# Offsets for seven images at a time, clamped by VectorE in their own stage, and far rows as nested branches

**Profile.** One profiled execution on the slowest core, in us unless ns is written; L12 is line 12 of the kernel. 1 busy time (PEld: TensorE's weight loads), 2 busy tenths in 40 slices (PEclk: granted clock), 3 DMA queues, 4 the chain that ended last, 5 costly groups with the idle time before them and its releaser, 6 DMA issues. The chain is left out here.

```text
span 4581.2 us, 80559 instructions
## 1 busy us (share of the span) xinstructions
PE 3673.3 (80%) x31993; PEld 1530.3 (33%) x31993; DVE 3305.6 (72%) x4227; ACT 1333.8 (29%) x2243; POOL 1655.3 (36%) x1023
## 2 busy tenths in 40 slices
PE   4989898989898989999999999999999764253113
PEld 2434343333333333333333333333333221121000
DVE  3959595959595969696868686878686713988644
ACT  1323232222222222323232223232323213254128
POOL 2626261616161626252525353534342104132000
PEclk9999999999999999999999999999999865677555
DMA  2020202020202020202020202121212144000119
GB/s 52 23 52 22 52 21 53 21 52 21 52 22 52 23 52 22 54 20 54 20 54 20 54 21 54 26 50 27 43 18 41 27 91 122 7 21 14 42 44 374
DMA packets 102741, 216.51 MB, mean 47 GB/s; under 512 B 46488, under 2 KB 83864, under 8 KB 94712
## 3 DMA queue, kind: packets, MB, share of 16 engines
q1 hardware_dynamic: 88600, 172.04, 14.3%
q10 hardware_dynamic: 13728, 38.97, 5.5%
HBM read 72.61 MB, written 60.87 MB: 29 GB/s over the span
## 5 line engine op out<-in xcount | busy, mean ns | idle before, releaser
L1046 DVE TENSOR_TENSOR prods<-pb,windows 128x896 f32<-128x896 f32 x1792 | 1834.7, 1082 | 124.7 <-PE pb L1281 115.6
L1303 PE MATMUL po<-prods,w 64*64 64x448 f32 x14784 | 1749.5, 543 | 12.1 <-ACT taken L776 7.4
L1281 PE MATMUL pb<-parts,sel_p 64*64 64x448 bf16 x7168 | 794.3, 370 | 59.4 <-DVE prods L1046 55.9
L1303 PEld LDWEIGHTS po<-prods,w 64*64 64x64 f32 x14784 | 643.3, 134 | 334.6 <-issue 143.8
L640 POOL TENSOR_SCALAR x_bin<-x_in,bin_s,bin_t 64x784 bf16<-64x784 f32 x240 | 715.9, 2983 | 46.6 <-issue 46.6
L1281 PEld LDWEIGHTS pb<-parts,sel_p 64*64 64x64 bf16 x7168 | 233.8, 106 | 877.9 <-DVE prods L1046 711.8
L776 ACT ACTIVATE taken<-po 64x448 f32<-64x448 f32 x224 | 120.7, 539 | 1065.8 <-PE po L1303 1064.5
L1376 PE MATMUL po<-prods,wdyn 128*64 128x448 f32 x1792 | 353.8, 545 | 13.5 <-DVE x_cur L991 6.9
L649 POOL TENSOR_TENSOR rest<-hat 64x448 f32<-64x448 f32 x112 | 127.4, 1138 | 530.7 <-ACT hat L735 530.7
L1223 PE MATMUL po<-x_bin,w 128*64 128x448 bf16 x2880 | 308.6, 374 | 0.0
L619 POOL TENSOR_TENSOR rstd<-var_eps,neg_half 128x1 f32<-128x1 f32 (+1 forms) x49 | 29.3, 599 | 763.7 <-DVE var_eps L907 761.1
(11 more groups left out here) (178 smaller groups left out, 4114.3 us busy)
## 6 DMA issues: line engine op xcount, KB each, us to landing
x_in<-in_x SPq DMA_DIRECT2D x112, 224.0 KB, 2.8
x_scratch<-x_cur SPq DMA_DIRECT2D x16, 1568.0 KB, 5.1
out<-y SPq DMA_DIRECT2D x16, 1568.0 KB, 18.4
front<-x_scratch SPq DMA_DIRECT2D x12, 1568.0 KB, 13.7
prods<-windows ACTq DMA_DIRECT2D x128, 97.5 KB, 6.2
prods<-windows SPq DMA_DIRECT2D x128, 97.5 KB, 6.7
im<-map_scratch SPq DMA_DIRECT2D x72, 101.4 KB
parts<-high SPq DMA_DIRECT2D x448, 14.0 KB, 1.8
```

The source lines that it names most:

```text
L1046: v.tensor_tensor(duo_slots(c, t).rearrange("p h (r c) -> p h r c", c=W), pb2[(i * BC + c * NDUO + t) % 2][:, :, 0:CH] .rearrange("p h (r ...
L1281: last = mm(bank(i, n, place(t, half))[s * C:(s + 1) * C, :], sel_p[rows_of, 8 * s + t % 8, :], parts[number % 2][rows_of, t // 8, :], sta ...
L1303: last = mm(po[s != half][half * C:(half + 1) * C, 0:CH], w1[rows_of, k, :], at_q, start=q == half, stop=q == NGROUPS - 1)
```

**Old kernel.**

| what | value |
|---|---|
| time, median of three | 4578.16 us |
| profiled execution, time / span | 4582.93 us / 4581.2 us |
| TensorE busy | 3673.3 us (80%) |
| VectorE busy | 3305.6 us (72%) |
| ScalarE busy | 1333.8 us (29%) |
| GpSimd busy | 1655.3 us (36%) |
| TensorE clock granted, mean | 0.89 of full |
| stage `offsets`, first issue to the next stage's | 3712.14 to 3835.25 us |
| stage `sampling`, to ScalarE's sigmoid | 3835.25 to 4438.48 us |
| stage `apply_gate`, first factor to the end | 4450.49 to 4581.2 us |

**Task.**

```python
catmap = jnp.concatenate([maxmap, avgmap], axis=1)           # (32, 2, 56, 56)
off = conv3x3(catmap, w_off) + b_off                         # (32, 18, 56, 56)
dy, dx = off[:, :, 0], off[:, :, 1]                          # 9 taps each
py = ys + ki - 1.0 + dy
px = xs + kj - 1.0 + dx
vals = _bilinear_gather(catmap, py, px)                      # zero outside the map
conv = jnp.einsum('bckhw,ock->bohw', vals, w_def) + b_def
bnout = batch_norm(conv)                                     # over the whole batch
return x * jax.nn.sigmoid(bnout)
```

**Patch.**

- `offsets` takes seven images at a time (126 rows in and out), in five groups; the last begins at image 25 and stores its last four images. All five groups have their own buffer, and their loads wait for nothing. Group 1 is loaded by ScalarE's queue. PSUM has eight buffers for four.
- Clamping the positions moves from GpSimd in `sampling` to VectorE in `offsets`: two operations on each chunk of 448 columns.
- Zeroing the image (VectorE) and the map strips (GpSimd), and loading the strips, move from `sampling` into `offsets`. The constant `base` is not loaded in `sampling` any more.
- In `sampling`, far rows and far columns, which were loops of 107 to 113 and of 28 steps, become nested branches that are left at the first row that does not occur; a loop is kept inside for what goes beyond.
- `apply_gate` takes some of its buffers from the image's memory.

```diff
-QN = 4
+QN = 7
...
+        image = kept("image", [P, IMG])
+        s_zi = keep.enter_context(nc.semaphore("image_zeroed"))
+        s_m = keep.enter_context(nc.semaphore("map_strips_loaded"))
+        offsets(nc, a, cat_dram, off_dram, image, front, s_zi, s_m, pairs)
...
-    groups = 2 * pairs // QN
+    firsts = [min(n, 2 * pairs - QN) for n in range(0, 2 * pairs, QN)]
+    NG_OFF = len(firsts)
     with ExitStack() as ctx:
-        im = [ctx.enter_context(nc.sbuf_tensor(f"im{n}", [K, H * MW], F32)) for n in range(2)]
+        im = [ctx.enter_context(nc.sbuf_tensor(f"im{n}", [K, H * MW], F32)) for n in range(NG_OFF)]
...
+        low = ctx.enter_context(nc.sbuf_tensor("low_bound", [M, HW], F32))
...
+        pq = [ctx.enter_context(nc.psum_tensor(f"pq{n}", [M, 512], F32)) for n in range(8)]
...
+        def load(engine, g):
+
+            src = cat_dram[firsts[g]:firsts[g] + QN].rearrange("n m r c -> (n m) (r c)")
+            for tap in range(9):
+                first = tap // 3 * MW + tap % 3
+                engine.dma_start(im[g][tap * 2 * QN:(tap + 1) * 2 * QN, 0:H * MW - 2],
+                                 src[:, first:first + H * MW - 2]).then_inc(s_im[g], 16)
+
         with nc.Block() as block:
             @block.sync
             def _(sp):
+                load(sp, 0)
...
+                here = a["base"]
+                for j in range(STRIPS):
+                    sp.dma_start(low[:, j * SP:(j + 1) * SP],
+                                 bass.AP(tensor=here.tensor, offset=j * N * 2 * SP,
+                                         ap=[[0, M // 2], [SP, 2], [1, SP]])).then_inc(s_pos, 16)
+                for g in range(2, NG_OFF):
+                    load(sp, g)
+                sp.wait_ge(s_z, 1)
+                for m in range(2):
+                    for j in range(STRIPS):
+                        r = RELS - j * SROWS
+                        sp.dma_start(front[j * N:(j + 1) * N, (m * RROWS + r) * MW:(m * RROWS + r + H) * MW],
+                                     cat_dram[:, m, 1:1 + H, :].rearrange("n r c -> n (r c)")).then_inc(s_m, 16)
+
+            @block.gpsimd
+            def _(pool):
+                nc.gpsimd.memset(front[:, :], 0.0).then_inc(s_z, 1)
...
+                for g in range(NG_OFF):
+                    pe.wait_ge(s_im[g], 9 * 16)
+                    for c in range(NCH):
+                        n = g * NCH + c
+                        if n >= 8:
+                            pe.wait_ge(s_of, n - 7)
+                        nc.tensor.matmul(pq[n % 8][:, 0:CH], w[:, :], shifted[g][:, c * ROWS:(c + 1) * ROWS, :],
+                                         start=True, stop=True).then_inc(s_cv, 1)
...
+                load(act, 1)
...
+                def store(g):
+                    act.wait_ge(s_cl, (g + 1) * NCH)
+                    new = g * QN - firsts[g]
+                    act.dma_start(off_dram[firsts[g] + new:firsts[g] + QN].rearrange("n c f -> (n c) f"),
+                                  off[g % 2][new * OFFC:, :]).then_inc(s_st[g % 2], 16)
+
+                for g in range(NG_OFF):
+                    if g >= 2:
+                        act.wait_ge(s_st[g % 2], 16 * (g // 2))
+                    for c in range(NCH):
+                        n = g * NCH + c
+                        act.wait_ge(s_cv, n + 1)
+                        nc.scalar.activation(off[g % 2][:, cols(c)], pq[n % 8][:, 0:CH], ACT.Identity,
+                                             bias=b[:, :]).then_inc(s_of, 1)
+                        if c == 2 and g > 0:
+                            store(g - 1)
+                store(NG_OFF - 1)
...
+            @block.vector
+            def _(dve):
+                v = nc.vector
+                v.memset(image[:, :], 0.0)
+                dve.wait_ge(s_pos, 16 * STRIPS)
+                v.tensor_scalar(low[:, :], low[:, :], -1.0, -1.0, ALU.mult, ALU.add)
+                dve.drain().then_inc(s_zi, 1)
+                for g in range(NG_OFF):
+                    for c in range(NCH):
+                        here = off[g % 2][:, cols(c)]
+                        dve.wait_ge(s_of, g * NCH + c + 1)
+                        v.tensor_tensor(here, here, low[:, cols(c)], ALU.max)
+                        dve.drain()
+
+                        v.scalar_tensor_tensor(here, low[:, cols(c)], float(H + 1), here, ALU.add, ALU.min)\
+                         .then_inc(s_cl, 1)
...
-                sp.dma_start(base[:, :], a["base"].rearrange("p m f -> p (m f)")).then_inc(s_c, 16)
-                for tile, name in consts:
-                    sp.dma_start(tile[tuple(slice(None) for _ in tile.shape)], a[name]).then_inc(s_c, 16)
...
                 offsets_of(0)
-                sp.wait_ge(s_z, 1)
-                for j in range(STRIPS):
-                    r = RELS - j * SROWS
-                    sp.dma_start(maps[0][j * N:(j + 1) * N, r * MW:(r + H) * MW],
-                                 cat_dram[:, 0, 1:1 + H, :].rearrange("n r c -> n (r c)")).then_inc(s_m, 16)
+                for tile, name in consts:
+                    sp.dma_start(tile[tuple(slice(None) for _ in tile.shape)], a[name]).then_inc(s_c, 16)
                 offsets_of(1)
...
-                for m in range(2):
-                    nc.gpsimd.memset(maps[m][:, :], 0.0)
                 nc.gpsimd.memset(nh[:, :], -0.5)
-                pool.drain().then_inc(s_z, 1)
-                pool.wait_ge(s_c, nconst)
                 for k in range(TAPS):
                     pool.wait_ge(s_off[k % 3], (k // 3 + 1) * 16 * 2 * STRIPS)
-                    here = raw[:, k % 3, :, :].rearrange("p m f -> p (m f)")
-                    nc.gpsimd.tensor_tensor(here, here, base[:, :], ALU.add)
-                    pool.drain()
-                    nc.gpsimd.tensor_scalar(here, here, -1.0, float(H), ALU.max, ALU.min)
-                    pool.drain()
-                    nc.gpsimd.tensor_tensor(here, here, base[:, :], ALU.subtract)
                     pool.drain().then_inc(s_held, 1)
...
-                act.wait_ge(s_z, 1)
-                for j in range(STRIPS):
-                    r = RELS - j * SROWS
-                    act.dma_start(maps[1][j * N:(j + 1) * N, r * MW:(r + H) * MW],
-                                  cat_dram[:, 1, 1:1 + H, :].rearrange("n r c -> n (r c)")).then_inc(s_m, 16)
                 act.wait_ge(s_c, nconst)
                 act.wait_ge(s_zi, 1)
+                act.wait_ge(s_one, 1)
...
-                v.memset(image[:, :], 0.0)
                 v.memset(total[:, :], 0.0)
...
                         def far_row(y, x0):
                             e = [hats[:, bass.ds(odd, 1), WX + n, :] for n in range(3)]
+                            dve.drain()
                             clamp(e[0], 0, held(y, RB - H, top) - 1)
                             clamp(e[1], 0, held(y, RB - H, top))
                             dve.drain()
                             row(y, x0, WX, e[2])
                             dve.drain()
 
+                        def far_columns(x0):
+                            dve.drain()
+                            for m in range(WX):
+                                clamp(part[:, m, :], 1, held(x0, RB - W, top) + (m - 1))
+                            clamp(hats[:, bass.ds(odd, 1), WX, :], 1, held(x0, RB - W, top) + (WX - 1))
+                            dve.drain()
+                            v.scalar_tensor_tensor(hat(0, WX - 1), part[:, 0:WX - 1, :], 1.0, part[:, 1:WX, :],
+                                                   ALU.add, ALU.subtract)
+                            v.scalar_tensor_tensor(hat(WX - 1), part[:, WX - 1, :], 1.0, hat(WX), ALU.add, ALU.subtract)
+                            dve.drain()
+                            far_rows(0, x0, WY)
+
                         for columns, chosen in ((WX, xlo + (WX - 1) <= xhi), (WX - 1, xhi <= xlo + (WX - 2))):
                             with dve.If(chosen):
                                 rows_of(0, columns)
 
+                        def far_rows(q, x0, stop):
+
+                            with dve.If(ylo + q <= yhi):
+                                if q < stop:
+                                    far_row(ylo + q, x0)
+                                    far_rows(q + 1, x0, stop)
+                                else:
+                                    with dve.Fori(stop, REACH) as n:
+                                        with dve.If(ylo + n <= yhi):
+                                            far_row(ylo + n, x0)
+
                         dve.wait_ge(s_hat, NHAT * k + NHAT)
-                        with dve.If(ylo + WY <= yhi):
-                            dve.drain()
-                            with dve.Fori(WY, REACH) as q:
-                                with dve.If(ylo + q <= yhi):
-                                    far_row(ylo + q, xlo)
+                        far_rows(WY, xlo, WY + 3)
                         with dve.If(xlo + WX <= xhi):
-                            dve.drain()
```

(83 more changed lines are left out.)

**After the run.** New time over old: 0.9827, so faster.

| what | before | after |
|---|---|---|
| median | 4575.64 us (4 runs, 4569.53 to 4582.35) | 4497.74 us (4 runs, 4493.54 to 4499.87) |
| ratio after / before | | 0.9827, 95% interval 0.9811 to 0.9842 |
| span of the profiled execution | 4581.2 us | 4491.8 us |
| VectorE busy | 3305.6 us | 3299.8 us |
| GpSimd busy | 1655.3 us | 1529.1 us |

The change makes the kernel 78 us faster; 162 us had been forecast, with 4446 us as the upper end of the range. So it is faster, but by half of what was expected. The timeline of the kernel after shows where the stretches now begin and end. Columns: start us, length us, engine (a q marks its queue), line, operation, tiles, count, and in brackets the idle time before it.

The account below looks back on a forecast made before the run. It took two stages in one serial chain as the bound, with DMA queues pacing offsets; 30 + 28 + 36 + 74 - 6 = 162 us off 4578 gave 4416 us, range 4388 to 4446 us.

Parts of the forecast that it names:

- The standstill: Sampling, 4320 to 4396 us: VectorE walks empty steps of the far loops; nested branches leave at once, gaining 74 us.
- GpSimd's clamping passes: Sampling's taps: without GpSimd's passes, VectorE's instructions beside them are no longer stretched, a gain of 36 us.
- Clearing, loading and clamping: From sampling's first issue to the first product: clearing, strips and GpSimd's passes leave, 57 to about 29 us, gaining 28.
- the price of the longer code: Tap loop: some sixteen more bodies of a far row, over which each tap must jump, cost 6 us.
- the unlikely way to end slower: Nine taps: jumping and fetching long code costs over 20 us in each, about 4600 us in all; chance of slower 0.02.
- the offsets stage: Offsets, 123 us: fewer chunks for TensorE, DMA queues then set the pace at about 93 us, a gain of 30.

Follow-up runs that it names:

- the loop of 392: The changed kernel with a shorter nest, six bodies of a far row in the code for eighteen: 4487.1 us, 0.9802 of the kernel before.

**Why the prediction was wrong.**

The kernel became 78 us faster (4575.6 to 4497.7 us), of 162 us forecast. Right direction; two terms of the sum were wrong, and they make up nearly all of the miss.

**The main cause of the gain, with its number.** The largest part is a standstill of 75.8 us that went; two further things were taken off VectorE's path in the sampling, and each gave about what the rows of the kernel before had said, 144.9 us together:

- The standstill: one tap has offsets beyond the first four columns. The old code then walked 28 + 113 = 141 counted steps, each guarded by a branch, and 137 of them were empty: every engine stood still for 75.8 us. Forecast 74 us; the gap is 3.4 us after. With the loops put back into the changed kernel it is 75.8 us again, and with the loops cut to a few steps 2.9 us.
- GpSimd's clamping passes had stretched VectorE's two-input operations that ran beside them (5.85 us for one that takes 2.61 us alone). Forecast 36 us; the taps of a kernel without the passes, but with the old loops, are 38.4 us shorter (508.7 us for 547.1).
- Clearing, loading and clamping left the beginning of the sampling: 57.2 to 26.5 us. Forecast 28 us, measured 30.7 us.

**First wrong term: the price of the longer code (6 us forecast, 61 us measured).** The prediction saw that each tap would have to jump over some sixteen more bodies of a far row, took it as one more short jump, and named a large price for it only as the unlikely way to end slower. In each tap VectorE idles 4.3 us on average ahead of the copy of the image, for 0.3 us before, and 5.1 us ahead of the next tap's range, for 2.4 us. It is the length, and not the nest: with short counted loops (about 290 instructions in the loop over the taps) the kernel takes 4442.4 us, and with 310 instructions behind a branch that is never taken 4504.3 us, as many microseconds of gaps as the changed kernel's. It is no price per instruction either: at 392 instructions the gap ahead of the range is the full 5.1 us, and that ahead of the copy 3.1 us on average, of 4.3 us at 632. The gaps go with instructions being fetched again: in the nine taps the instruction queue brings in 6 packets before the change, 56 after it, 46 with the loop of 392, and 5 and 56 without and with the 310 dead instructions, and they begin within the long gaps. The Trainium skill, "Runtime: NRT & Kernel Launch", section "Instruction fetch mechanics", says that an engine's instructions are held in two blocks of 256, fetched ahead in sequence only, and that a taken branch out of them has to wait for a fetch. The runs agree in kind: the gaps stand behind jumps, hold these fetches, and come up between about 290 and 392 instructions. The loop of 392 would fit into two such blocks and yet pays, so the measurement does not bear out a plain limit of 512; where the blocks' borders lie in this program isn't known.

The trace of the kernel before held no price for this. Their 2.3 us at each jump back came with hardly a fetch (6 packets in nine taps), and they stand in the run with short loops as well, so no fetch makes them. Small idle times at the jumps of a short loop could not say what those of a long one would be, and the forecast took them as if they did.

**Second wrong term: the offsets stage (30 us forecast, 0 measured).** It takes 123.3 us for 123.1. The prediction took the old loads' share of the DMA engines (0.43 with eight rows each) as room that fourteen rows would fill, at an unchanged pace of each engine. They did fill it, 0.88 busy. At the old pace that would have given 137 GB/s (67 / 0.43 x 0.88); the rate was 105, with a tenth more bytes of copies (8.2 MB for 7.5, as 72 loads of 101.4 KB make 7.5 and not the 7.3 of the forecast), and the strips and bounds beside them. The term failed at the step from a busy share to a rate. Fourteen neighbouring partitions take only so much: with the rows landing nine partitions apart, and nothing else changed, the same loads run at 240 to 253 GB/s, the stage falls to 85.1 us (93 had been forecast for it), and the kernel to 4465.1 us. The Trainium skill, "SBUF — State Buffer", section "Door 1: The DMA port swizzle", says that the rate depends on how many of 16 ports the partitions reach, and that four neighbours share one; fourteen neighbours are about four ports. The measured 105 and 240 to 253 GB/s agree with that in kind, and so do the 67 to 76 GB/s of eight neighbours in the kernel before, read from 3714 to 3730 us, when TensorE had not begun and the loads had the queues to themselves. The order of the loads probably made it worse: TensorE's first matmul waited 42.7 us for tiny loads that stood behind a group of copies, and came 36.8 us after the stage's first issue, where before they went first and it came after 18.5 us. With one more group put ahead of them on ScalarE's queue it came after 50.1 us and the stage took 134.4 us. How much of the 123 us that order alone costs was not tried; with the rows spread, the same order let the first matmul come after 14.8 us.

With both terms as measured the sum is 30.7 + 38.4 + 75.8 - 61 - 0.2 = 84 us; the medians show 78 us, the two spans 89 us.

**What to carry to other kernels.**

Code in a loop has a price even where it is jumped over: before unrolling or nesting a rare path inside a hot loop, count the instructions of the whole loop, and afterwards compare the packets of the instruction queue with those of before (154 and 205 in the whole kernel here). A short loop with few steps (4442 us here) was better than a nest (4498 us), but the one measured leaves out what larger offsets would need; whether a short loop that also covers those keeps the gain was not tried. For loads, a high busy share of the DMA engines is not a high rate: compare GB/s with another stage of the same trace, and if it is low with few rows per transfer, spread the rows over the partitions. When a stage is made to load everything ahead, put the small tensors that its first instruction needs in front.

**What was not expected of the hardware.**

- DMA engines were 0.88 busy at 105 GB/s with rows on 14 neighbouring partitions, and 0.80 busy at 240 GB/s with the same rows nine partitions apart. Using two queues that write to different neighbourhoods (108 to 119 GB/s) did not give that.
- A branch over 310 never-run instructions, in a loop of nine taps, cost 62 us: VectorE idled mostly 3.9 us at the jump for 0.2 us, and 5.0 us at the jump back for 2.3 us, and 56 packets of instructions came in for 5.
- An empty step of a counted loop, guarded by a branch, costs VectorE about 0.55 us (75.8 us less 2.9 us, over the 133 steps that were cut from 141).
- Only VectorE's operations with two inputs were stretched beside GpSimd. The range's reduction at 4015.49 us, with one input, took its usual 0.97 us while GpSimd's pass ran from 4015.48 us on. Not every operation with two inputs was: at 4210.20 us a 3,136-column product took its usual 3.42 us, and GpSimd's pass, which began 0.21 us behind it, took 6.60 us, where the pass at 4024.79 us, which began ahead of VectorE's product, took 3.51 us and the product was the one stretched. In these cases the later one paid.
